# Store order at the end of attention, weight order in the prologue, and four norm chains with two plain stores

### What does this kernel compute?

```python
x = x + (softmax(q k^T / 8) v) @ Wo + bo            # q from layernorm(x) (32,128,256); k, v from ctx (32,128,192); 16 heads of 64
z = layernorm(x)
top2 of z @ Wg + bg -> softmax weights              # 8 experts
h = gelu(z @ W1[e] + b1[e]); y = h @ W2[e] + b2[e]  # 256 -> 1024 -> 256
x = x + layernorm(z + sum of weighted y) * gamma + beta
```

### What was edited?

SyncE stores pieces 4 to 7 of the last group before it loads expert 0. In the prologue the weights are loaded, split and used in the order key, query, value, and the split of the output weights moves into step 0 of the first group. The final norm runs in four chains of two groups; the last two groups add the attention result, loaded earlier, on VectorE and are stored plainly by SyncE.

```diff
-TAIL = (2, 3, 3)
+TAIL = (2, 2, 2, 2)
+ADDED = 6
-PRO = ["c0", "c1", "x0", "x1", "k6", "v6", "q6", "k7", "v7", "q7"]
+PRO = ["c0", "c1", "x0", "x1", "k6", "q6", "k7", "q7", "v6", "v7"]
 # SyncE, turn(g)
+                for n in range(4, PIECES):
+                    store_piece(g, n)
                 if last:
                     drained(sp, g, ("q5", 0), ("k5", 0), ("v5", 0))
                     for half in piece_stored:
                         sp.wait_ge(half, (NG - 1) * (PIECES // 2) * 32)
                     weights.load(sp, 0)
-                for n in range(4, PIECES):
-                    store_piece(g, n)
 # SyncE, prologue
-            for n, src in ((1, Wk), (0, Wv)):
+            load_context_weights(1, Wk)
             sp.dma_start(wq_stage..., Wq...).then_inc(w_in[2], 16)
+            load_context_weights(0, Wv)
             sp.dma_start(wo_stage..., Wo...).then_inc(w_in[3], 16)
...
-            sp.wait_ge(w_ready, 2)
+            sp.wait_ge(w_ready, 3)
             load_w1(0)
 # ScalarE, turn(g), behind exponentials(g, m, 1)
+                    if is_first(g) and m == 0:
+                        late_weights_hi(1, wo_hi, wo_stage)
 # ScalarE, prologue
             tokens_hi(-1)
+            late_weights_hi(0, wq_hi, wq_stage)
+            keys(-1, NM - 2)
             weights_hi(0, wv_hi, wv_end)
-            late_weights_hi(0, wq_hi, wq_stage)
-            keys_and_values(-1, NM - 2)
             queries(-1, NM - 2)
-            keys_and_values(-1, NM - 1)
-            late_weights_hi(1, wo_hi, wo_stage)
+            keys(-1, NM - 1)
             queries(-1, NM - 1)
+            values(-1, NM - 2)
+            values(-1, NM - 1)
 # VectorE, turn(g), behind sums_of(g, m, 1, link)
+                    if is_first(g) and m == 0:
+                        late_weights(1, wo_lo, wo_hi, wo_stage)
 # VectorE, prologue
             tokens_lo(-1)
+            late_weights(0, wq_lo, wq_hi, wq_stage)
             weights_lo(1, 0, wv_lo, wv_hi, wv_end)
-            late_weights(0, wq_lo, wq_hi, wq_stage)
-            late_weights(1, wo_lo, wo_hi, wo_stage)
 # TensorE, project_out(g, m)
+                if is_first(g) and m == 3:
+                    pe.wait_ge(w_ready, 4)
 # TensorE, prologue
+            pe.wait_ge(w_ready, 1)
+            project_keys(-1, NM - 2)
+            drained(pe, -1, ("x0", 0), ("x1", 0))
             pe.wait_ge(w_ready, 2)
-            project_context(-1, NM - 2)
-            drained(pe, -1, ("x0", 0), ("x1", 0))
+            project_tokens(-1, NM - 2)
+            project_keys(-1, NM - 1)
+            project_tokens(-1, NM - 1)
             pe.wait_ge(w_ready, 3)
-            project_tokens(-1, NM - 2)
-            project_context(-1, NM - 1)
-            project_tokens(-1, NM - 1)
+            project_values(-1, NM - 2)
+            project_values(-1, NM - 1)
             pe.wait_ge(small_in, 64)
-            pe.wait_ge(w_ready, 4)
 # SyncE, expert phase
             sp.wait_ge(weights.came, LOADED * E)
...
+            for g in range(ADDED, NG):
+                sp.dma_start(x2_all[:, g - ADDED, :, :], rows_of(out, g)).then_inc(x2_in, 16)
             sp.wait_ge(added, 16 * SLOTS)
             for g in range(NG):
                 sp.dma_start(sum_all[:, g, :, :], rows_of(sum_dram, g)).then_inc(sum_in[g], 16)
+            for g in range(ADDED, NG):
+                sp.wait_ge(finished, g - ADDED + 1)
+                sp.dma_start(rows_of(out, g), sum_all[:, g, :, :]).then_inc(put, 16)
 # GpSimd, end: accumulating stores
-            for g in range(NG):
+            for g in range(ADDED):
                 pool.wait_ge(scaled, g + 1)
                 add_out(g)
 # VectorE, end: finish(g) multiplies by gamma, and for g >= ADDED adds x2_all
             scale(0)
-            scale(1)
-            for g in range(TAIL[0]):
-                finish(g)
-            scale(2)
-            for g in range(TAIL[0], NG):
+            for i in range(1, len(TAIL)):
+                scale(i)
+                for g in range(sum(TAIL[:i - 1]), sum(TAIL[:i])):
+                    finish(g)
+            for g in range(NG - TAIL[-1], NG):
                 finish(g)
```

More of the change, by code:

```diff
@@ L465, in _, with load_context_weights @@
             load_c(0)
-            for n, src in ((1, Wk), (0, Wv)):
+            def load_context_weights(n, src):
                 sp.dma_start(stage[:, n, 0:INNER], src[0:P, :]).then_inc(w_in[n], 16)
@@ L668, in projected @@
                 queries(g, m)
-                keys_and_values(g, m)
+                keys(g, m)
+                values(g, m)
             def queries(g, m):
@@ L674, in queries, with keys, values @@
                 nc.scalar.activation(qT[:, m % 2, :], ring[:, b, :], ACT.Copy, scale=DH ** -0.5).then_inc(free[b], 1)
-            def keys_and_values(g, m):
+            def keys(g, m):
                 b = filled(act, f"k{m}", g)
                 nc.scalar.activation(kT[:, m % 2, :], ring[:, b, :], ACT.Copy).then_inc(free[b], 1)
+            def values(g, m):
                 b = filled(act, f"v{m}", g)
@@ L1004, in project_context, with project_keys, project_values @@
                 mm(ring[:, bv, :], cT_end_lo[DH:P, t], wv_end[DH:P, half], start=False, stop=True).then_inc(full[bv], 1)
+            def project_keys(g, m):
+                cols = slice(chunk(m) * P, chunk(m) * P + P)
+                bk = take(pe, f"k{m}", g)
+                three(ring[:, bk, :], wk_hi[:, cols], wk_lo[:, cols], cT_hi[:, :], cT_lo[:, :], True, False)
+                mm(ring[:, bk, :], wk_end[:, cols], cT_end_hi[:, :], start=False, stop=False)
+                mm(ring[:, bk, :], wk_end[0:DH, cols], cT_end_lo[0:DH, :], start=False, stop=True).then_inc(full[bk], 1)
+            def project_values(g, m):
+                c = chunk(m)
+                bv = take(pe, f"v{m}", g)
+                t, half = slice(c % GB * P, c % GB * P + P), slice(c // GB * 512, c // GB * 512 + 512)
+                three(ring[:, bv, :], cT_hi[:, t], cT_lo[:, t], wv_hi[:, half], wv_lo[:, half], True, False)
+                mm(ring[:, bv, :], cT_end_hi[:, t], wv_end[:, half], start=False, stop=False)
+                mm(ring[:, bv, :], cT_end_lo[DH:P, t], wv_end[DH:P, half], start=False, stop=True).then_inc(full[bv], 1)
             def scores(g, m):
@@ L1177, in experts @@
         y = sb("y", [P, 2, D])
-        sum_all = sb("sum_all", [P, NG, GB, D])
+        sum_all, x2_all = sb("sum_all", [P, NG, GB, D]), sb("x2_all", [P, NG - ADDED, GB, D])
         gamma_all = sb("gamma_all", [P, D])
@@ L1192, in experts @@
         meta_ready, token_ready, b2w_ready, added = sem("meta_ready"), sem("token_ready"), sem("b2w_ready"), sem("added")
-        params_in = sem("params_in")
+        params_in, x2_in, finished, put = sem("params_in"), sem("x2_in"), sem("finished"), sem("out_stored")
         sum_in = [sem(f"sum{g}_in") for g in range(NG)]
@@ L1220, in _ @@
                 sp.dma_start(sum_all[:, g, :, :], rows_of(sum_dram, g)).then_inc(sum_in[g], 16)
+            for g in range(ADDED, NG):
+                sp.wait_ge(finished, g - ADDED + 1)
+                sp.dma_start(rows_of(out, g), sum_all[:, g, :, :]).then_inc(put, 16)
+            sp.wait_ge(put, 16 * (NG - ADDED))
         @block.gpsimd
@@ L1267, in add_out @@
                 pool.dma_start(rows_of(out, g), sum_all[:, g, :, :], accum_op=ALU.add).then_inc(stored, 16)
-            for g in range(NG):
+            for g in range(ADDED):
                 pool.wait_ge(scaled, g + 1)
                 add_out(g)
-            pool.wait_ge(stored, 16 * NG)
+            pool.wait_ge(stored, 16 * ADDED)
         @block.scalar
@@ L1397, in finish @@
                 dve.wait_ge(normed, g + 1)
-                nc.vector.tensor_tensor(sum_all[:, g, :, :], sum_all[:, g, :, :],
-                                        gamma_all[:, :].unsqueeze(1).to_broadcast([P, GB, D]), ALU.mult).then_inc(scaled, 1)
+                scale_by_gamma = nc.vector.tensor_tensor(sum_all[:, g, :, :], sum_all[:, g, :, :],
+                                                         gamma_all[:, :].unsqueeze(1).to_broadcast([P, GB, D]), ALU.mult)
+                if g < ADDED:
+                    scale_by_gamma.then_inc(scaled, 1)
+                else:
+                    link(scale_by_gamma)
+                    nc.vector.tensor_tensor(sum_all[:, g, :, :], sum_all[:, g, :, :], x2_all[:, g - ADDED, :, :], ALU.add).then_inc(finished, 1)
             dve.wait_ge(params_in, 16)
+            dve.wait_ge(x2_in, 16 * (NG - ADDED))
             scale(0)
-            scale(1)
-            for g in range(TAIL[0]):
-                finish(g)
-            scale(2)
-            for g in range(TAIL[0], NG):
+            for i in range(1, len(TAIL)):
[3 more added lines that the diff above has]
+            for g in range(NG - TAIL[-1], NG):
                 finish(g)
```

### What did one profiled run look like?

One profiled execution on the slowest core, in us unless ns is written; L12 is line 12 of the kernel. 1 busy time (PEld: TensorE's weight loads), 2 busy tenths in 40 slices (PEclk: granted clock), 3 DMA queues, 4 the chain that ended last, 5 costly groups with the idle time before them and its releaser, 6 DMA issues. The chain is left out here.

```text
span 1204.9 us, 27620 instructions
## 1 busy us (share of the span) xinstructions
PE 1053.6 (87%) x8003; PEld 919.9 (76%) x8004; DVE 674.5 (56%) x1596; ACT 586.0 (49%) x1423; POOL 609.4 (51%) x864
## 2 busy tenths in 40 slices
PE   4899999999999999999241999999999999999900
PEld 3688888888888888888141899999889999999800
DVE  4555666766676576657224555555555555555563
ACT  3666676666667666666210443434334343434332
POOL 1456677677877767786142234343333434434311
PEclk9999999999999999999665999999999999999965
DMA  9123253444425344242434526236555263622157
GB/s 298 70 88 141 93 187 125 132 166 127 162 105 189 114 131 166 104 165 93 150 122 123 171 35 189 50 60 179 143 134 158 37 166 83 182 50 44 27 157 130
DMA packets 95863, 152.07 MB, mean 126 GB/s; under 512 B 12752, under 2 KB 63312, under 8 KB 95824
## 3 DMA queue, kind: packets, MB, share of 16 engines
q1 hardware_dynamic: 70864, 119.97, 30.1%
q0 software_dynamic: 14448, 21.96, 10.2%
q10 hardware_dynamic: 10512, 9.65, 3.0%
HBM read 86.33 MB, written 65.22 MB: 126 GB/s over the span
## 5 line engine op out<-in xcount | busy, mean ns | idle before, releaser
L607 POOL TENSOR_TENSOR probs<-probs,row_rec 128x512 f32<-128x512 f32 x128 | 132.3, 1039 | 125.0 <-DVE row_rec L818 124.9
L1288 ACT ACTIVATE hid<-hid 128x512 f32<-128x512 f32 x142 | 89.8, 632 | 172.0 <-DVE hid L1350 172.0
L687 ACT ACTIVATE probs<-s_ps,neg_max 128x128 f32<-128x128 f32 x512 | 147.2, 385 | 43.8 <-DVE neg_max L881 43.8
L1414 PE MATMUL yo_ps<-w_hi,hT_hi 128*128 x568 | 165.1, 291 | 2.8 <-issue 1.7
L881 DVE TENSOR_REDUCE neg_max<-s_ps 128x4 f32<-128x512 f32 x128 | 82.5, 686 | 139.3 <-PE s_ps L1013 139.1
L1416 PE MATMUL yo_ps<-w_hi,hT_lo 128*128 x568 | 159.6, 281 | 0.0
L1415 PE MATMUL yo_ps<-w_lo,hT_hi 128*128 x568 | 159.2, 280 | 0.0
L206 POOL TENSOR_TENSOR cells<-cells 128x1 f32<-128x1 f32 x194 | 37.7, 194 | 223.2 <-DMA sum_dram<-y,token 96.5
L1283 ACT ACTIVATE hT_hi<-ht_ps 128x512 fp32r<-128x512 f32 x142 | 77.2, 595 | 118.6 <-PE ht_ps L1451 118.6
L1237 POOL DMA_INDIRECT sum_dram<-y,token x71 | 113.1, 1593 | 40.1 <-issue 32.6
L1350 DVE TENSOR_TENSOR hid<-h_ps,b_all 128x512 f32<-128x512 f32 x142 | 98.2, 692 | 59.6 <-PE h_ps L1416 42.3
(11 more groups left out here) (184 smaller groups left out, 2627.1 us busy)
## 6 DMA issues: line engine op xcount, KB each, us to landing
stage<-in_L_ffn_W SPq DMA_DIRECT2D x16, 1024.0 KB, 6.4
w_split<-piece_hi SPq DMA_DIRECT2D x64, 256.0 KB, 2.2
w_split<-piece_lo SPq DMA_DIRECT2D x64, 256.0 KB, 2.4
w_hi<-w_split SPq DMA_DIRECT2D x32, 512.0 KB, 3.3
w_lo<-w_split SPq DMA_DIRECT2D x32, 512.0 KB, 3.7
tile<-routed_in ACTq DMA_DIRECT2D x69, 129.0 KB, 2.1
tokens<-in_x SPq DMA_DIRECT2D x8, 512.0 KB, 3.6
x_bo<-in_x SPq DMA_DIRECT2D x8, 512.0 KB, 3.7
```

Of the source, the lines that this page charges most:

```text
L607: pool.tensor_tensor(probs[:, m % 2, a, :, :], probs[:, m % 2, a, :, :], row_rec[:, a, :].unsqueeze(2).to_broadcast([P, GB, P]), ALU.mult) ...
L687: last = nc.scalar.activation(probs[:, m % 2, a, b, :], s_ps[:, a, b, :], ACT.Exp, bias=neg_max[:, a, b:b + 1])
L1288: nc.scalar.activation(hid[:, 512 * a:512 * a + 512], hid[:, 512 * a:512 * a + 512], ACT.Gelu).then_inc(h_ready, 1)
L1414: mm(out, a_hi, b_hi, start=start, stop=False)
```

### How fast was the old version?

| | |
|---|---|
| median of 3 runs | 1206.14 us (1205.98 to 1206.78) |
| the profiled execution | 1206.9 us, span 1204.9 us |
| PE busy | 1053.6 us, 87% |
| DVE busy | 674.5 us, 56% |
| POOL busy | 609.4 us, 51% |
| ACT busy | 586.0 us, 49% |
| DMA over the span | 126 GB/s |
| mean granted TensorE clock, 0.946 of full; 606 to 658 us | 0.57 |

### What happened to the run time?

Faster: a run takes 2.9% less time than it did.

The changed kernel takes 1170.48 us (median of 4, 1170.0 to 1171.67) beside 1206.06 us for the kernel before: a ratio of 0.9707, 95% interval 0.969 to 0.9724, or 35.6 us less. The forecast was 1167 us, with a range of 1160 to 1174 us. The profiled execution has a span of 1168.2 us, 36.7 us less than before.

The account below looks back on a forecast made before the run. In three places, the prologue, the end of attention and the end, TensorE or VectorE sets the time by waiting. Gains of 29.5 + 1.5 + 4.5 + 4 = 39.5 us gave a forecast of 1167 us, between 1160 and 1174 us.

Parts of the forecast that it names:

- The main cause: End of attention: with the stores first, GpSimd's wait for a piece buffer before splitting piece 6 goes, about 29.5 us.
- The clock at the end of attention: End of attention: with a shorter pause the last projection also runs partly at the full clock, an estimated 1.5 us.
- the load stays just off the path: End of attention: expert 0's load issued by about 611 us, token stores and pads by 619, last scatter ending near 623.
- 2 us of clock kept: Prologue: 5 us earlier scores plus 2 us of clock kept, less 2.5 us for conversions inside the first step: 4.5 us.
- The end: Final norm: four chains of 8 tiles instead of two of 12, and two plain stores following, taken as 4 us.

### Why was the prediction right, and the two steps that were not?

**The main cause.** The gain comes from SyncE's store order at the end of attention. In the kernel before GpSimd stood 29.47 us in front of piece 6, because the store that frees its buffer was issued behind expert 0's load, whose ten transfers each wait for the one before. Everything from the last probabilities to the scatter stood behind GpSimd. The forecast counted 29.5 us for this wait. With only the stores moved ahead of the load, the kernel was 28.1 us faster (24.6 to 31.5) of the 35.3 us of the whole change, and the wait was gone. With the load still ahead but its transfers not waiting for each other, the wait fell to 12.7 us and the kernel was 13.4 us faster than before (11.3 to 15.3), so the waiting of its parts made more than half of it.

**The clock at the end of attention.** The forecast took 1.5 us for a last projection nearer to the full clock. From the last probabilities to the first scatter of the last group it is now 27.9 us (602.86 - 575.00), and it was 30.0 us: 2.2 us less. The view by stretches (columns: stretch and its length; busy time and instructions of PE, PEld, DVE, ACT, POOL; granted clock, DMA share, GB/s) goes with this, first the kernel before, then the changed one:

```profile
609.00:615.00 6.00, 4.68 (x22) 4.18 (x24) 0.00 (x0) 1.19 (x2) 5.24 (x6) 0.50 0.45 169
```

```profile
575.00:581.00 6.00, 5.55 (x59) 4.76 (x59) 3.49 (x10) 2.39 (x4) 4.14 (x6) 1.00 0.70 215
```

In the kernel before TensorE came to this work out of 29.7 us of idling and was granted half its full clock, 1.2 GHz; after the change it came straight from the step before and had all of it. With the store order changed alone the same distance was 27.8 us, with the full clock in its first 6 us; in the kernel in which GpSimd still waited 12.7 us it was 29.4 us, again with half the clock.

**The step that failed: "the load stays just off the path".** The forecast had the later load issued by 611 us, the token stores and pads behind it by 619 us, and the last scatter end near 623 us, so that the scatter would still end last, and counted nothing for the handover to the expert phase. It did not end last. The last scatter was issued at 611.8 us; no scatter of that group took more than 6.6 us to land, so they were over by about 618.4 us. The attention store (the last group's attention result to `out`), which follows the load, the token store and four pads (filler rows behind an expert's routed rows) in SyncE's program, was issued only at 616.9 us and landed at 620.3 us, and the first tile load followed at 621.1 us. That is 9.3 us behind the last scatter's issue, where the kernel before had 4.9 us. The load's issue did end within 2 us of the forecast, at 609.4 us, but by luck: it began 5 us earlier than assumed (576.1 us, not 581) and took 33.3 us, not 29.9.

SyncE's order alone does not explain it. With all pads moved to ScalarE's queue, SyncE issued the attention store 4.8 us sooner after the scatter, but that store then took 10.7 us to land instead of 3.4, and no time came back (ratio 0.971 against 0.9707). With the load's parts not waiting for each other, the load was over early, the distance was 4.5 us, and about 4 us of time came back. So what counted was which transfers ran together there, as far as these two runs show, and not how early SyncE issued the attention store. The early end of the load also took the 512 KB token store out of that stretch, so how much of the loss is the load's own last transfers stays open.

**The step that failed in the prologue: "2 us of clock kept".** The forecast was 4.5 us: 5 us earlier scores, 2 us of clock, less 2.5 us for the conversion of the output weights inside the first step. The scores start 4.7 us earlier on the mean of four traces with each order; the single pair of traces showed 6.8 us, but the start moves by some us from run to run with either order. The conversion cost 2.1 us, as a wait of TensorE on ScalarE. The clock gave nothing back, as the stretches in which it fell show, the kernel before and then the changed one:

```profile
35.00:40.00 5.00, 4.91 (x26) 4.07 (x27) 2.90 (x6) 2.73 (x9) 0.83 (x1) 0.66 0.00 0
```

```profile
40.00:45.00 5.00, 4.82 (x36) 4.04 (x38) 3.60 (x13) 2.56 (x7) 3.55 (x4) 0.66 0.29 111
```

Before, the granted clock fell after TensorE's 3.74 us of waiting in front of the first scores; after the change it fell as far, behind the 2.1 us wait inside the first step. So 4.7 - 2.1 = 2.6 us remain, and 2.6 us is also the mean lead with which the new prologue reaches the last group. Timed alone, the prologue change was worth 2.8 us (0.7 to 5.0).

**The end.** Four us were forecast, 3.8 us is the difference of the two traces, and 4.8 us (2.3 to 7.2) was timed with that part alone. The forecast read that an accumulating store lands later than the plain ones that replace the last two. The traces bear this out for the slowest: the eight accumulating stores of before took 5.4 to 13.2 us to land, the two plain ones 6.1 to 6.7 us. But the six that still accumulate now take 5.1 to 9.4 us, with a median of 6.2 us, no longer than the plain ones with 6.4 us. Whether the shorter chains or the plain stores gave the 3.8 us is not shown.

In sum: 29.5 for the wait, 2.2 for the clock, some 2.6 for the prologue and 3.8 for the end, less 2 to 4 for the handover, make 34 to 36 us; 35.6 us were measured and 39.5 forecast. Against the forecast, the handover cost 2.4 us at the start of the expert phase that were not counted, the prologue gave 1.9 us too little, and the clock at the end of attention 0.7 us more. The forecast held because the one large term was a wait that a single row showed whole.

### What carries over to other kernels?

When a wait for a buffer is long, look at what stands ahead of the releasing transfer in the program of the engine that issues it. Here a load whose parts wait for each other stood in front of a small store, and it made another engine wait 29.5 us. Moving the load later is not free either: write down which transfers will then run beside it and when each lands, not only when its issue ends. Issuing one store sooner bought nothing here, where the DMA engines were already busy some eight tenths of the stretch. And a clock that falls after one wait is not kept by removing that wait, if a shorter one a few us later makes it fall again, as in the prologue here.

### What was not expected of the hardware?

The "unchained" kernels in this section are those in which the ten transfers of expert 0's load do not wait for each other; "pads on ScalarE" has all pad stores issued from ScalarE's queue. The distance from the last scatter's issue to the first tile load was 4.5 to 4.9 us in the three kernels whose load was over by then, and 9.3 to 11.9 us in the three in which it was not:

| kernel | last scatter issued | first tiles loaded | distance | first expert transposes | distance from scatter |
|---|---|---|---|---|---|
| before | 648.23 | 653.12 | 4.9 | 658.08 | 9.9 |
| before, load unchained | 628.01 | 632.90 | 4.9 | 637.86 | 9.9 |
| changed, load unchained | 613.72 | 618.23 | 4.5 | 623.19 | 9.5 |
| changed | 611.83 | 621.08 | 9.3 | 624.07 | 12.2 |
| store order alone | 617.39 | 628.74 | 11.4 | 631.20 | 13.8 |
| changed, pads on ScalarE | 614.43 | 626.37 | 11.9 | 629.49 | 15.1 |

In the crowded kernels the expert phase starts 2.5 to 3.1 us behind the first tile load, in the others 5.0 us, so that 4.4 us of delay to the load cost the changed kernel only 2.4 us at the start of the phase. What else the phase waits for in the uncrowded kernels stays open.

Unchained, the load of the kernel before kept the DMA engines nine tenths busy or more in most slices, as the DMA view from 566 to 587 us shows (40 slices, busy tenths):

```profile
DMA  9999999252368999999999999999999999985200
```

Chained, from 576 to 614 us in the changed kernel, they had gaps between the parts:

```profile
DMA  9859393859845971970194059038428989998989
```
